# Query bias as a TensorE product, the keys' RMS constant as a column, and three rotating DRAM sums, in an attention and mixture-of-experts kernel

## The edit

The query bias no longer goes through ScalarE and VectorE operands. It is loaded into rows 0 and 32 of a cleared tile of 64 rows, scaled by ScalarE into fp16 with a low part made by VectorE in row 32, and each query product gets one term more: this tile times a tile of ones. The instructions that read the query product then cover both heads at once (512 columns). The keys' RMS constant is one more column beside each key, so that ScalarE's sum of squares contains it and VectorE's multiply and add goes away. There are three arrays of sums instead of four, taken in turn, and they are read behind the experts 29, 30 and 31, in eight pieces each.

```diff
+RK_EPS_COLUMN = (RK_ADD / RK_MUL)**0.5
-NACC = 4
+NACC = 3
-ACC_OF = [(e + 1) % 3 for e in range(21)] + [1, 2, 3, 1, 2, 3, 1, 2, 3, 2, 3]
+ACC_OF = [e % 3 for e in range(32)]
+READ_ORDER = (2, 0, 1)
...
+        BIAS_ROWS = 64
+        bias16, ones_row = sb("bias16", [BIAS_ROWS, NH * HD], F16), sb("ones_row", [BIAS_ROWS, GT], F16)
+        brow = spare[0:BIAS_ROWS, 0:NH * HD]
...
-        CH = 4
+        CH = 8
...
             load_q(0)
+            sp.wait_ge(brow_zero, 1)
+            for row in (0, 32):
+                sp.dma_start(brow[row:row + 1, :], bq.rearrange("(o n) -> o n", o=1)).then_inc(ld_brow, 16)
...
-            for n in range(NACC):
-
-                sp.wait_ge(y_done, -(-(n + 1) * B * H // EW))
+            sp.wait_ge(y_done, -(-NACC * B * H // EW))
+            for n in READ_ORDER:
+
                 sp.wait_ge(added[n], 16 * ACC_OF.count(n))
...
+                        pe.wait_ge(bias_ready, 1)
...
                         mm = products(q_ps[rw % 2][:, n * GT:(n + 1) * GT],
+                                      [(bias16[:, h * HD:(h + 1) * HD], ones_row[:, :])] +
                                       [(w[:, c, h * HD:(h + 1) * HD], t[:, c, :, :]) for c in range(C)
                                        for w, t in ((wq_h, xT_h), (wq_h, xT_l), (wq_l, xT_h))])
...
+            act_e.wait_ge(ld_brow, 32)
+            act_e.activation(bias16[:, :], brow, ACT.Copy, scale=Q_SCALE).then_inc(bias_high, 1)
...
-                    act_e.activation(k_sq[:, :], kv_sb[rw % 2][:, 0:HD], ACT.Square,
-                                     accum_out=ssk[:, :]).then_inc(ssk_ready, 1)
+                    act_e.activation(k_sq[:, :], kv_sb[rw % 2][:, 0, :], ACT.Square, scale=RK_MUL**0.5,
+                                     accum_out=norm_arg[:, NF - 1:NF]).then_inc(ssk_ready, 1)
...
-                    for n in range(2):
-                        h = gw * HPG + bw * 2 + n
-                        ins = act_e.activation(qT_h[:, h, :], q_ps[rw % 2][:, n * GT:(n + 1) * GT], ACT.Identity,
-                                               bias=bq_s[:, h:h + 1])
+                    act_e.copy(qT_h[:, h0:h0 + 2, :].rearrange("p h t -> p (h t)"), q_ps[rw % 2][:, :])
                     wait(act_e, sumsq_done, W)
-                    for n in range(2):
-                        h = gw * HPG + bw * 2 + n
-                        ins = act_e.activation(q_sq[:, n, :, :].rearrange("p b t -> p (b t)"),
-                                               q_ps[rw % 2][:, n * GT:(n + 1) * GT], ACT.Square, bias=bq_s[:, h:h + 1])
-                    ins.then_inc(q_squared, 1)
+                    act_e.activation(q_sq[:, :, :, :].rearrange("p n b t -> p (n b t)"), q_ps[rw % 2][:, :],
+                                     ACT.Square).then_inc(q_squared, 1)
...
+            dve.memset(brow, 0.0).then_inc(brow_zero, 1)
+            dve.memset(ones_row[:, :], 1.0)
+            dve.wait_ge(bias_high, 1)
+            dve.scalar_tensor_tensor(bias16[32:33, :], brow[32:33, :], Q_SCALE, bias16[32:33, :], ALU.mult,
+                                     ALU.subtract).then_inc(bias_ready, 1)
...
-                if has(U + AHEAD_K, NU):
-                    dve.wait_ge(ssk_ready, U + AHEAD_K + 1)
-                    dve.tensor_scalar(norm_arg[:, NF - 1:NF], ssk[:, :], RK_MUL, RK_ADD, ALU.mult, ALU.add).then_inc(rk_arg, 1)
...
-                    for n in range(2):
-                        h = gw * HPG + bw * 2 + n
-                        ins = dve.scalar_tensor_tensor(qT_l[:, h, :], q_ps[rw % 2][:, n * GT:(n + 1) * GT], bq_s[:, h:h + 1],
-                                                       qT_h[:, h, :], ALU.add, ALU.subtract)
-                    ins.then_inc(q_split, 1)
+                    h0 = gw * HPG + bw * 2
+                    dve.tensor_tensor(qT_l[:, h0:h0 + 2, :].rearrange("p h t -> p (h t)"), q_ps[rw % 2][:, :],
+                                      qT_h[:, h0:h0 + 2, :].rearrange("p h t -> p (h t)"), ALU.subtract).then_inc(q_split, 1)
...
-            for n in range(1, NACC):
-                for c in range(CH):
-                    t = slice(c * B // CH, (c + 1) * B // CH)
-                    dve.wait_ge(ld_acc[0][c], 16)
-                    dve.wait_ge(ld_acc[n][c], 16)
-                    if n > 1:
-                        dve.wait_ge(part_sum, (n - 2) * CH + c + 1)
-                    dve.tensor_tensor(sums[0][:, t, :], sums[0][:, t, :], sums[n][:, t, :],
-                                      ALU.add).then_inc(summed if n == NACC - 1 else part_sum, 1)
+            first, second, third = READ_ORDER
+            for c in range(CH):
+                t = slice(c * B // CH, (c + 1) * B // CH)
+                dve.wait_ge(ld_acc[first][c], 16)
+                dve.wait_ge(ld_acc[second][c], 16)
+                dve.tensor_tensor(sums[first][:, t, :], sums[first][:, t, :], sums[second][:, t, :], ALU.add).then_inc(part_sum, 1)
+            for c in range(CH):
+                t = slice(c * B // CH, (c + 1) * B // CH)
+                dve.wait_ge(part_sum, c + 1)
+                dve.wait_ge(ld_acc[third][c], 16)
+                dve.tensor_tensor(sums[first][:, t, :], sums[first][:, t, :], sums[third][:, t, :], ALU.add).then_inc(summed, 1)
...
+            for n in range(2):
+                pool.memset(kv_sb[n][:, :, HD:HD + 1], RK_EPS_COLUMN)
...
+                    if has(U + AHEAD_K - 1, NU):
+                        pool.wait_ge(rq_arg, U + AHEAD_K)
                     if has(U + AHEAD_K, NU):
-                        pool.wait_ge(rk_arg, U + AHEAD_K + 1)
-                    else:
-                        pool.wait_ge(rq_arg, U + AHEAD_K)
+                        pool.wait_ge(ssk_ready, U + AHEAD_K + 1)
```

More of the change, by code:

```diff
@@ L110, in xattn_moe_program @@
         q_sq = sb("q_sq", [P, 2, GS, P])
-        kv_sb = [sb(f"kv_sb{n}", [P, 2 * HD]) for n in range(2)]
-        k_sq = sb("k_sq", [P, HD])
+        kv_sb = [sb(f"kv_sb{n}", [P, 2, HD + 1]) for n in range(2)]
+        k_sq = sb("k_sq", [P, HD + 1])
         kn = [sb(f"kn{n}", [P, HD]) for n in range(2)]
-        ssk = sb("ssk", [P, 1])
         NF = GS * 2 + 1
@@ L143, in xattn_moe_program @@
         empty_row = sb("empty_row", [P, ROW])
-        prow = sb("prow", [NH + 2, P])
+        prow = sb("prow", [2, P])
+        BIAS_ROWS = 64
+        bias16, ones_row = sb("bias16", [BIAS_ROWS, NH * HD], F16), sb("ones_row", [BIAS_ROWS, GT], F16)
         wcls_sb = sb("wcls_sb", [NE, H])
         cols = sb("cols", [P, 160])
-        bq_s, kqw = sb("bq_s", [P, NH]), sb("kqw", [P, 1])
+        kqw = sb("kqw", [P, 1])
         wclsT = cols[:, 32:160].rearrange("p (c n) -> p c n", c=C)
@@ L171, in xattn_moe_program @@
         ld_w, ld_wl, ld_xe = sem("ld_w"), sem("ld_wl"), [sem(f"ld_xe{n}") for n in range(NXE)]
-        ld_acc = [[sem(f"ld_acc{n}_{c}") for c in range(4)] for n in range(NACC)]
+        ld_acc = [[sem(f"ld_acc{n}_{c}") for c in range(8)] for n in range(NACC)]
         table_clear, sums_clear, x2_stored, rows_out = sem("table_clear"), sem("sums_clear"), sem("x2_stored"), sem("rows_out")
@@ L178, in xattn_moe_program @@
         const_step, consts, w_high, w_low = sem("const_step"), sem("consts"), sem("w_high"), sem("w_low")
+        brow_zero, ld_brow, bias_high, bias_ready = sem("brow_zero"), sem("ld_brow"), sem("bias_high"), sem("bias_ready")
         cols_ps, cols_sb, cols_ready = sem("cols_ps"), sem("cols_sb"), sem("cols_ready")
@@ L186, in xattn_moe_program @@
             sem(n) for n in ("q_done", "q_squared", "q_split", "sumsq_done", "rq_arg"))
-        kv_done, kv_copied, ssk_ready, rk_arg, norm_ready, kn_ready, vh_ready, v_split = (
-            sem(n) for n in ("kv_done", "kv_copied", "ssk_ready", "rk_arg", "norm_ready", "kn_ready", "vh_ready", "v_split"))
+        kv_done, kv_copied, ssk_ready, norm_ready, kn_ready, vh_ready, v_split = (
+            sem(n) for n in ("kv_done", "kv_copied", "ssk_ready", "norm_ready", "kn_ready", "vh_ready", "v_split"))
         kT_done, kTh_ready, kT_split = sem("kT_done"), sem("kTh_ready"), sem("kT_split")
@@ L276, in _ @@
                 sp.dma_start(kv_c[:, c, :, 1, :], Wv[rows, :].rearrange("p (g d) -> p g d", d=HD)).then_inc(ld_kv, 16)
-            sp.dma_start(prow[0:NH, :], bq.rearrange("(h d) -> h d", d=HD)).then_inc(ld_rows, 16)
-            sp.dma_start(prow[NH:NH + 1, :], qn_w.rearrange("(o d) -> o d", o=1)).then_inc(ld_rows, 16)
-            sp.dma_start(prow[NH + 1:NH + 2, :], kn_w.rearrange("(o d) -> o d", o=1)).then_inc(ld_rows, 16)
+            sp.dma_start(prow[0:1, :], qn_w.rearrange("(o d) -> o d", o=1)).then_inc(ld_rows, 16)
+            sp.dma_start(prow[1:2, :], kn_w.rearrange("(o d) -> o d", o=1)).then_inc(ld_rows, 16)
             sp.dma_start(wcls_sb[:, :], w_cls).then_inc(ld_cls, 16)
@@ L362, in _ @@
                 sp.wait_ge(summed, c + 1)
-                sp.dma_start(out_v[:, t, :], sums[0][:, t, :]).then_inc(out_stored, 16)
```

(33 more changed lines are left out.)

## The program it belongs to

```python
# attention: hidden_states (16, 128, 256), encoder_hidden_states (16, 128, 256)
q = (hidden_states @ Wq + bq).reshape(b, s, NH, HD).transpose(0, 2, 1, 3)
k = (encoder_hidden_states @ Wk + bk).reshape(b, se, NKV, HD).transpose(0, 2, 1, 3)
v = (encoder_hidden_states @ Wv + bv).reshape(b, se, NKV, HD).transpose(0, 2, 1, 3)
q = _rmsnorm(q, qn_w)            # x * rsqrt(mean(x*x) + 1e-6) * w
k = _rmsnorm(k, kn_w)
probs = softmax(q @ k^T * scale + attention_mask)
out = (probs @ v) @ Wo
# experts
y = (silu(g) * u) @ w_down       # per expert, 128 rows each
routed_out = sum over a token's experts of w_r * y
x = x + attention(layernorm(x));  x = x + experts(layernorm(x))
```

## The kernel as it stood

| | before |
|---|---|
| median of 3 runs | 600.22 us (599.19 to 603.02) |
| profiled execution, its own time | 601.76 us |
| span of the profiled execution | 599.3 us |
| TensorE matmul busy | 481.6 us (80%) |
| VectorE busy | 443.8 us (74%) |
| ScalarE busy | 382.9 us (64%) |
| GpSimd busy | 361.4 us (60%) |
| instructions | 13231 |

### One profiled run, no edit

One profiled execution on the slowest core, in us unless ns is written; L12 is line 12 of the kernel. 1 busy time (PEld: TensorE's weight loads), 2 busy tenths in 40 slices (PEclk: granted clock), 3 DMA queues, 4 the chain that ended last, 5 costly groups with the idle time before them and its releaser, 6 DMA issues.

```text
span 599.3 us, 13231 instructions
## 1 busy us (share of the span) xinstructions
PE 481.6 (80%) x4203; PEld 408.9 (68%) x4203; DVE 443.8 (74%) x1451; ACT 382.9 (64%) x1348; POOL 361.4 (60%) x385
## 2 busy tenths in 40 slices
PE   3689999999999999999999999999863008888600
PEld 2577888898898898789789878988642006666400
DVE  3678989989989988998998899799773202444336
ACT  3589888887888788798878879888631002333100
POOL 1244444444887679488768948867847671777520
PEclk9799999999999999999999999999986557999955
DMA  7900999100520150042010001002600003788889
GB/s 184 300 21 7 311 334 353 45 2 1 191 85 2 60 172 1 0 157 76 0 60 24 1 0 45 7 1 69 190 1 30 6 7 87 133 137 144 206 229 364
DMA packets 57583, 60.57 MB, mean 101 GB/s; under 512 B 7954, under 2 KB 52921, under 8 KB 57540
## 3 DMA queue, kind: packets, MB, share of 16 engines
q1 hardware_dynamic: 46788, 53.69, 28.5%
q0 software_dynamic: 10752, 6.35, 7.2%
HBM read 37.94 MB, written 38.88 MB: 128 GB/s over the span
## 4 chain that ended last, share of the span: by engine, by line
PE 21%; DVE 20%; POOL 17%; issue 15%; ACT 12%; DMA 12%; SPq 2%; DVEq 0%; POOLq 0%; ACTq 0%
POOL expert_rows L1019 11%; PE bank L371 11%; DMA token_sums<-q_parts 8%; ACT prob L635 6%; PE bank L477 4%; DVE prob L914 4%; POOL prob L1057 3%; PE bank L515 3%; POOL norm L1031 3%; DVE nb L923 2%; DVE oT_l L890 2%; DMA q_parts<-expert_rows 2%; DVE arena L988 1%; DVE pT_l L884 1%; DMA arena<-L_xattn_Wq 1%
## 5 line engine op out<-in xcount | busy, mean ns | idle before, releaser
L1019 POOL DMA_INDIRECT expert_rows<-sendbuf,slot_idx x112 | 113.3, 1012 | 37.0 <-issue 27.9
L635 ACT ACTIVATE prob<-prob,nb 128x128 f32<-128x128 f32 x256 | 99.5, 393 | 29.6 <-DVE nb L923 29.5
L1057 POOL TENSOR_TENSOR prob<-prob,rps 128x512 f32<-128x512 f32 x64 | 69.1, 1080 | 71.5 <-DVE rps L952 71.0
L1031 POOL TENSOR_TENSOR norm<-norm_arg,mhalf 128x5 f32<-128x5 f32 x65 | 77.1, 1185 | 44.7 <-DVE norm_arg L899 44.3
L371 PE MATMUL bank<-xT_h,arena 128*128 128x256 f16 x512 | 97.4, 278 | 0.5 <-DVE xT_l L748 0.4
L477 PE MATMUL bank<-wo_h,oT_h 128*128 128x256 f16 x256 | 70.3, 275 | 10.4 <-DVE oT_l L890 10.1
L515 PEld LDWEIGHTS bank<-ones,q_sq 128*128 128x128 f32 x512 | 67.6, 194 | 11.9 <-ACT q_sq L619 3.4
L1075 POOL DMA_INDIRECT token_sums<-q_parts x32 | 49.5, 1547 | 37.2 <-DVE q_parts L976 17.9
L914 DVE SCALAR_TENSOR_TENSOR prob<-bank,norm,mask_sb 128x128 f32<-128x128 f32 x256 | 71.4, 340 | 0.0
L371 PE MATMUL bank<-xT_l,arena 128*128 128x256 f16 x256 | 71.2, 278 | 0.0
L477 PE MATMUL bank<-wo_h,oT_l 128*128 128x256 f16 x256 | 70.1, 274 | 0.0
(11 more groups left out here) (146 smaller groups left out, 1320.9 us busy)
## 6 DMA issues: line engine op xcount, KB each, us to landing
arena<-token_sums SPq DMA_DIRECT2D x16, 512.0 KB, 6.5
token_sums<-zeros SPq DMA_DIRECT2D x3, 2048.0 KB, 8.0
expert_rows<-empty_row SPq DMA_DIRECT2D x1, 4624.0 KB, 20.0
q_parts<-expert_rows SPq DMA_DIRECT2D x32, 144.5 KB, 2.6
arena<-L_ffn_w_gate_up SPq DMA_DIRECT2D x2, 1792.0 KB, 15.4
arena<-L_ffn_w_gate_up SPq DMA_DIRECT2D x2, 1280.0 KB, 19.5
xg<-x SPq DMA_DIRECT2D x8, 256.0 KB, 3.4
cg<-ctx SPq DMA_DIRECT2D x8, 256.0 KB, 2.9
```

The lines of the kernel that those rows point to most:

```text
L635: ins = act_e.activation(p_h, p_h, ACT.Exp, bias=nb[r % 2][:, h:h + 1], accum_out=psm[r % 2][:, h:h + 1])
L1019: pool.indirect_dma_start(out=table, out_offset=bass.IndirectOffsetOnAxis(ap=idx[:, bb, k:k + 1], axis=0), in_=rows[:, bb, :], in_offset=N ...
L1031: pool.tensor_tensor(norm[:, (r + AHEAD_K - 1) % UPG, :], norm_arg[:, :], mhalf[:, :], ALU.pow).then_inc(norm_ready, 1)
L1057: pool.tensor_tensor(prob[k][:, :, :], prob[k][:, :, :], rps[k][:, :].rearrange("p (h o) -> p h o", o=1).to_broadcast([P, HPG, P]), ALU.mu ...
```

## Expected

The prediction took TensorE to set the pace while the attention units run. Its terms: 600.2 + 14.0 - 4 + 2 - 5.5 = 606.7, rounded to 606.5 us, range 599 to 613.

## On the chip

Run time went up by 3.4%.

The kernel became slower: 621.43 us (median of 4 runs, 619.09 to 622.65) against 599.74 us (599.19 to 603.02), a ratio of 1.0345 with a 95% interval of 1.0296 to 1.0395. The profiled execution took 620.85 us, its span is 619.1 us, 19.8 us longer than before.

The account below looks back on a forecast made before the run.

Parts of the forecast that it names:

- the price of the new products: Attention units: two more products of 256 columns in each of 64 units, 0.109 us each, add 14.0 us of TensorE work.
- TensorE's recovered idle time: Attention units: TensorE idles 1.6 to 2.4%, mostly waiting for VectorE's oT_l, 10.1 us in all; 4 us taken as recovered.
- The relief on VectorE and ScalarE: Attention units: merging 256-wide query instructions into 512-wide ones saves some 0.26 us a unit on VectorE, about that per ScalarE pair.
- The start: Ahead of the units: clearing, loading and splitting the bias row is new serial work, 2.7 us, of which 2 are booked.
- The end: Final adds and reads: later reading and three sums instead of four undo part of 10 us of slowing; 5.5 us saved.
- The other side: Whole kernel, strongest opposing case: all 10 us of TensorE's waiting go and the tail gains its full 10 us, giving 596 us.

## Afterwards

### Why the prediction was wrong

The prediction gave 606.5 us with a range of 599 to 613; the kernel took 621.43 us. The direction was right, but by luck: with the bias tiles padded to 128 rows, so that the new products ran at the pace that the prediction had assumed, the kernel took 599.88 us against 599.7 for the kernel before. What made it slower was a cost that the prediction did not have.

- **The step that failed: the price of the new products.** It took two more products in each of the 64 attention units at the pace of a stream of 128-row products, 0.109 us each, 14.0 us in all. That pace is right for the columns: with 128 rows the shortest unit period is 6.20 us, and without the products 5.98 us. But the change feeds tiles of 64 rows into a stream of 128-row products, each alone, so that TensorE changes rows four times a unit. Each change cost 0.105 us: the period (from one unit's sum of squares to the next's) is 6.62 us with four changes, 6.41 us with two (both products side by side), 6.20 us with none. This is the main cause of the slower kernel: with 128 rows instead of 64 and nothing else changed it took 599.88 us instead of 621.43. At a change the weight load starts together with its product (both at 300.78 us), while elsewhere in that stream it starts up to 0.11 us ahead. Whether the late load makes the gap, or both come from something else in the change, no run separates.
  The Trainium skill, "TensorEngine Tiling (Array Packing)", section Key Properties, says "Mode switching requires drain", of a change of the tiling mode; its section "When to Use Tiling" names 2x row tiling for a contraction of 64 rows. A price at each change, 0.105 us here, agrees with that; no run shows the drain itself. The Trainium skill, "TensorE: Matmul & The Clock Gate", section "Step-by-step: what each phase is for", says that weight loads are pulled ahead of running matmuls if the row groups don't conflict or the load goes to the background buffer. In the changed kernel's trace the loads run ahead within the 128-row stream (301.00 for the product at 301.11 us) and not at the changes of rows (300.78 and 300.99 us, both with their products).
- **TensorE's recovered idle time, 4 us.** It was too small. With 128 rows TensorE has 14 us of new streaming (0.22 us in 64 units), and yet the units take 400.3 us against 400.2 before. So some 14 us that TensorE did not stream before were filled. The step went by the busy share (97.6 to 98.4%), which hides idle time: each 256-column product is shown as busy for 0.27 us though the next can start after 0.109, so up to 0.16 us of every gap counts as busy. The waits for VectorE's oT_l, 10.1 us, which the step named as most of the idle time, were the wrong place to look: 5.5 us of them lay behind 430 us, past the units' steady stretch, and 6.7 us are there still after the change. The relief on VectorE and ScalarE is real: VectorE's pair of 2 x 471 ns became one instruction of 678 ns, 0.26 us less as forecast, and each of ScalarE's two pairs lost 0.36 us, more than the 0.26 taken for each, for which no row was shown; without the products the units take 395.0 us, 5.2 less than before. The rest of the 14 us is waiting time into which the new products fell; this split is worked out from those sums, not isolated by a run.
- **Why the loss is 21 us and not 41.** 0.64 us in 64 units would be 41 us, and the units grew by 21.4. The first eight units, whose chain of waits runs mostly through ScalarE and VectorE, didn't grow: they took 39.0 us before and 37.4 us after, from the first batch of squares to the eighth. The other 56 grew by 23 us, where 0.64 us each would make 36; some 13 us fell into time that TensorE did not stream before.
- **The start, 2 us.** Near in size, but by luck: the serial work was put at 2.7 us, and clearing (1.78 us), loading (3.47), scaling (1.92) and splitting (2.28) the bias row take from 1.29 to 11.15 us. They delay the first layer norm from 3.61 to 11.18 us, but the first unit's squares only by 3.5 us, since before the change the chain waited for the query weights until 18.74 us.
- **The end, 5.5 us saved.** The mechanism was right: the adds that had slowed to 9.59 and 8.38 us beside the reads take 3.8 to 4.1 us on the chain again, and the stretch from the last rows scattered to the experts to the end is 5.2 us shorter in the trace. The end put alone into the kernel before brought 1.9 us when timed (interval 0 to 3.7), so the term was probably too large.
- **The other side, 596 us.** It did not come, but the way to it was half real: it took TensorE's waits of about 10 us as removed altogether, and some 14 us were filled; of the 10 us that it expected from the end, 5.2 came in the trace. What it lacked was the price of changing rows.

### What to carry to other kernels

Before a small product is put into a stream of full ones, look at its rows, not only at its columns: here padding the contraction from 64 to 128 rows with zeros made the added products three times cheaper (0.11 instead of 0.32 us each). Where padding isn't possible, small products should stand side by side, so that the rows change once in and once out: that alone took the kernel from 621.43 to 609.61 us. A busy share of 98% on TensorE did not mean 2% idle here: some 14 us of new products fitted into 400 us. Compare the period with the sum of the starts' spacings. When work moves from relieved engines to the one that sets the pace, price the move in one unit's period first.

### What the runs showed of the hardware

TensorE's change between fp16 products of 64 and 128 rows cost some 0.10 us in either direction at full granted clock (0.105 by the unit's period), about as much as streaming 256 columns (0.109 us), and the profile shows the engine busy through it: 100.00 of 100 us. The cost isn't in the length of the instructions (0.28 us for the 64-row product, 0.27 to 0.28 us for its neighbours), only in the spacing of their starts. The gap came behind products of 128 columns as behind those of 256. Two 64-row products in a row ran 0.12 us apart, nearly like full ones. An indirect add into the DRAM sums took 3.8 to 4.1 us on the chains shown where no reads ran beside it, and 8.38 and 9.59 us where reads of finished sums did.
